# Copying the four-block table from the main table in memory, once per image, instead of writing it from SBUF tile by tile

**Profiler page.** The page is one execution under the profiler, slowest core; times in us unless marked ns, Lnnn a source line. Parts: engine busy times, 40 slices in busy tenths (PEclk is TensorE's granted clock), DMA queues, the critical chain, the costliest instruction groups (busy, mean ns, idle before and its releaser), DMA issues.

```text
span 3011.3 us, 70459 instructions
## 1 busy us (share of the span) xinstructions
PE 2310.5 (77%) x21314; PEld 1755.0 (58%) x21314; DVE 2063.8 (69%) x3755; ACT 888.6 (30%) x1404; POOL 1247.0 (41%) x1158
## 2 busy tenths in 40 slices
PE   3656596388768976997698859885989598949977
PEld 2333242275756675666566756674767477647765
DVE  6999507654696659766876686667766776767755
ACT  1333004214223421442143214431343133423222
POOL 0000002167535643564366425542665265524561
PEclk9878797589989988999799979997999799979989
DMA  4100110322411231123222231213221322141220
GB/s 110 42 28 28 46 56 1 116 56 60 136 44 50 53 114 57 48 62 95 75 55 54 75 96 48 57 52 115 52 58 51 121 56 51 46 129 43 52 59 14
DMA packets 142471, 192.68 MB, mean 64 GB/s; under 512 B 39392, under 2 KB 107342, under 8 KB 139838
## 3 DMA queue, kind: packets, MB, share of 16 engines
q0 software_dynamic: 42960, 99.63, 12.9%
q1 hardware_dynamic: 89696, 83.38, 8.5%
q10 hardware_dynamic: 9278, 3.81, 0.7%
HBM read 122.80 MB, written 63.93 MB: 62 GB/s over the span
## 4 chain that ended last, share of the span: by engine, by line
PE 54%; DVE 20%; issue 13%; SPq 4%; ACT 4%; DMA 2%; POOLq 2%; POOL 1%; DVEq 1%; ACTq 0%
PE psum L690 14%; PE psum L707 14%; PE psum L584 7%; PE psum L568 5%; PE psum L530 4%; SPq L383 4%; PE psum L671 3%; PE psum L593 2%; DMA block_table<-arena 2%; ACT arena L877 1%; DVE arena L1319 1%; PE psum L549 1%; ACT arena L882 1%; PE psum L660 1%; DVE arena L1393 1%
## 5 line engine op out<-in xcount | busy, mean ns | idle before, releaser
L437 POOL DMA_INDIRECT arena<-corner_table,arena x1011 | 1074.6, 1063 | 428.8 <-issue 413.6
L1393 DVE TENSOR_TENSOR arena<-arena 128x1152 f32<-128x1152 f32 x448 | 581.9, 1354 | 99.6 <-POOLq L422 49.3
L707 PE MATMUL psum<-arena 128*128 128x128 f16 x9216 | 552.7, 223 | 94.3 <-issue 56.0
L690 PE MATMUL psum<-ident,arena 128*128 128x128 f32 x4608 | 578.2, 280 | 39.2 <-DVE arena L1393 37.5
L707 PEld LDWEIGHTS psum<-arena 128*128 128x128 f16 x9216 | 545.2, 100 | 104.0 <-issue 103.4
L690 PEld LDWEIGHTS psum<-ident,arena 128*128 128x128 f32 x4608 | 522.0, 146 | 59.7 <-issue 59.2
L448 POOL DMA_INDIRECT arena<-block_table,arena x127 | 151.7, 1195 | 800.3 <-issue 800.3
L877 ACT ACTIVATE arena<-psum,biasT,w1scale 128x512 f32<-128x512 f32 x512 | 354.5, 782 | 38.4 <-PE psum L568 37.4
L921 ACT ACTIVATE arena<-psum 128x384 f16<-128x384 f32 x192 | 94.1, 490 | 882.8 <-PE psum L660 882.8
L584 PE MATMUL psum<-arena,w 128*64 128x512 f32 x1024 | 247.9, 605 | 0.0
L1366 DVE TENSOR_SCALAR arena<-arena,pixel 128x1152 f16<-128x1152 f16 x512 | 225.4, 516 | 3.5 <-ACT arena L921 3.5
(11 more groups left out here) (239 smaller groups left out, 2993.5 us busy)
## 6 DMA issues: line engine op xcount, KB each, us to landing
corner_table<-arena SPq DMA_DIRECT2D x64, 448.0 KB
block_table<-arena SPq DMA_DIRECT2D x208, 128.0 KB
arena<-c_dft SPq DMA_DIRECT2D x16, 1024.0 KB, 4.7
arena<-corner_table,arena POOLq DMA_INDIRECT x1011, 3.2
arena<-L_ffn_W ACTq DMA_DIRECT2D x4, 512.0 KB
out_dram<-X SPq DMA_DIRECT2D x8, 256.0 KB, 3.9
block_table<-arena SPq DMA_DIRECT2D x16, 127.0 KB
arena<-block_table,arena POOLq DMA_INDIRECT x127, 3.5
```

Of the source, the lines that this page charges most:

```text
L437: pool.indirect_dma_start(out=ring[:, slot, k, :], out_offset=None, in_=table_rows_of[parity], in_offset=bass.IndirectOffsetOnAxis(ap=ista ...
L690: mm = nc.tensor.matmul(P_TA[g // 4][:, g % 4 * P:(g % 4 + 1) * P], prod[:, slot, k, :], ident[:, :], start=(k == 0), stop=(k == K - 1), i ...
L707: mm = nc.tensor.matmul(P_PICK[p][:, k * P:(k + 1) * P], onehot[:, i, p * PCOLS + k * P:p * PCOLS + (k + 1) * P], tab16[:, part, g, i, :], ...
L1393: V.tensor_tensor(prod[:, slot].rearrange("p k (q c) -> p (k q) c", q=4), ring[:, place].rearrange("p k (q c) -> p (k q) c", q=4), weights ...
```

**Timings so far.**

| | us |
|---|---|
| median of 3 runs | 3020.82 (3019.62 to 3021.33) |
| profiled execution, its own time | 3013.02 |
| its span in the trace | 3011.3 |
| TensorE busy (matmul) | 2310.5 (77%) |
| VectorE busy | 2063.8 (69%) |
| GpSimd busy | 1247.0 (41%) |
| ScalarE busy | 888.6 (30%) |
| mean granted TensorE clock | 0.899 |
| device memory read / written | 122.80 MB / 63.93 MB |

**Reference program.**

```python
v = (x @ v_w + v_b).reshape(b_, h_, w_, G, C)
deform = (x @ qd_w + qd_b).reshape(b_, h_, w_, G, K, 2)
scale = (x @ qs_w).reshape(b_, h_, w_, G, K, 1) + dscale
deform = (deform + prior) * jax.nn.sigmoid(scale) * MAX_SCALE
weights = (x @ qw_w + qw_b).reshape(b_, h_, w_, G, K)
# gather(y, x): v at the pixel, 0 outside the image
samp = gather(y0, x0) * (wy0 * wx0)[..., None] + gather(y0, x0 + 1) * (wy0 * wx1)[..., None] \
     + gather(y0 + 1, x0) * (wy1 * wx0)[..., None] + gather(y0 + 1, x0 + 1) * (wy1 * wx1)[..., None]
out = jnp.einsum('bhwgkc,bhwgk->bhwgc', samp, weights)
out = out.reshape(b_, h_, w_, G * C) @ out_w + out_b
```

**Change tried.** The four shifted writes per tile are gone from the loop over tiles. Instead SyncE waits until all eight tiles of the image's main table have landed, and then issues four copies from `corner_table` to `block_table`, one per shift, each of all 991 rows (991 x 2 groups x 512 B). The buffers' semaphores now count one write per tile (16) instead of five (80), and the gathers wait for a new semaphore of the copies, `p_block`, instead of those of the buffers.

```diff
-TABLE_WRITES = 16 * 5
...
+        p_block = sem("p_block")
...
                     sp.dma_start(tables[parity][i], vt[i % VT].rearrange("p g q c -> p (g q c)")).then_inc(p_tab[i % VT], 16)
-                    for r, shift in enumerate(SHIFTS):
-                        first, end = max(0, i * P - shift), min(BASES, (i + 1) * P - shift)
-                        sp.dma_start(block_tables[parity][first:end, :, r, :],
-                                     vt[i % VT][first + shift - i * P:end + shift - i * P, 0:GA].rearrange("p g q c -> p g (q c)")
-                                     ).then_inc(p_tab[i % VT], 16)
+                for n in range(VT):
+                    wait_alone(sp, p_tab[n], 16 * (T // VT) * (b + 1))
+                blocks = tables[parity].rearrange("n p (g r) -> (n p) g r", g=GD)
+                for r, shift in enumerate(SHIFTS):
+                    sp.dma_start(block_tables[parity][:, :, r, :], blocks[shift:shift + BASES, 0:GA, :]).then_inc(p_block, 16)
...
             def gathers(b, parity):
-                for s in range(VT):
-                    wait_alone(pool, p_tab[s], TABLE_WRITES * (T // VT) * (b + 1))
+                wait_alone(pool, p_block, 16 * KC * (b + 1))
                 wait_alone(pool, p_mask, b + 1)
...
# ScalarE, before a buffer is refilled (VectorE likewise, with wait_alone)
-                        act.wait_ge(p_tab[i % VT], TABLE_WRITES * (T // VT * b + i // VT))
+                        act.wait_ge(p_tab[i % VT], 16 * (T // VT * b + i // VT))
...
# VectorE, at the end of samples
                 for n in range(2, VT):
-                    wait_alone(dve, p_tab[n], TABLE_WRITES * (T // VT) * (b + 1))
+                    wait_alone(dve, p_tab[n], 16 * (T // VT) * (b + 1))
```

More of the change, by code:

```diff
@@ L402, in _ @@
             for s in range(VT):
-                sp.wait_ge(p_tab[s], TABLE_WRITES * B * T // VT)
+                sp.wait_ge(p_tab[s], 16 * B * T // VT)
+            sp.wait_ge(p_block, 16 * KC * B)
         @block.gpsimd
@@ L1230, in samples @@
                     if i >= VT or not isinstance(b, int):
-                        wait_alone(dve, p_tab[i % VT], TABLE_WRITES * (T // VT * b + i // VT))
+                        wait_alone(dve, p_tab[i % VT], 16 * (T // VT * b + i // VT))
                     dve.wait_ge(p_v, 2 * (T * b + i) + 2)
```

**Outcome.** Slower: a run takes 33.2% more time than it did.

The changed kernel takes 4023.37 us (median of 4, 4018.93 to 4029.38) against 3020.22 us for the kernel before (median of 4) on the same chip: a ratio of 1.3325 (95% interval 1.33 to 1.335), a third slower. That is 1003 us more, 125 us for each of the 8 images. The profiled execution spans 4017.2 us at a mean granted TensorE clock of 0.80.

The account below looks back on a forecast made before the run. The prediction took sampling-stage transfers to be the limit, with TensorE, which sets the end, waiting behind them. 3021 - 96 (shorter buffer waits) + 6 (first image's copy) = 2931 us, with 2895 to 2975 us eight times in ten.

Parts of the forecast that it names:

- the duration of the copy: After an image's last main-table write, copying 4.1 MB needs 13.6 us, or 27 us if reading and writing both count.
- the index work before the mask: Work before the gathers start, 559.3 to 588.5 us in the first image, into which the copy was to roughly fit.
- The rival that was named: Block-table copy: 512 B pieces at a fifth of the rate, 70 to 100 us, about 3080 us; slower had chance 0.08.
- The estimate that follows a late start: In the slow case every image's gathers start late and TensorE waits 15 to 25 us each.
- The size of the gain from taking the writes out of the loop: Sampling stage: of about 14.5 us buffer wait per image, 2 to 3 stay and 12 go, 96 us over 8 images.
- The charge of 6 us for the first image: Added once, because the first image's copy has no further slack behind the mask, unlike later images.
- The reason given for that gain: Sampling-stage transfers were the limit, DMA engines 98% busy at 299 GB/s; the change more than halves the bytes behind each buffer.
- the buffer wait: In sampling, tile i+4 waits for all five writes of tile i before refilling its buffer, about 14.5 us per image.

**Why the prediction was wrong.**

**The main cause.** Each copy from table to table has 991 rows in its outermost dimension, and 991 is prime. Such a copy ran on a single DMA engine of the 16, as the shares show. The four copies of the first image took 191.3 us from the first issue to the first gather, at a mean DMA share of 0.07 and 22 GB/s, and every later image had such a delay. The gathers start only when the copy has landed, so GpSimd waited 1454.7 us in total, 182 us an image, and VectorE and TensorE behind it, 133.1 and 131.9 us in the second image. With nothing changed but each copy cut into 976 rows (a multiple of 16) and 15, the first image's copies took at most 16.5 us and the kernel 2923.43 us, 1100 us less, which is more than the whole loss. Cut into 982 rows (twice a prime) and 9, they ran at a share of 0.14 and took 97.7 us, and the kernel 3281.6 us. The Trainium skill states the rule, in "DMA: Bandwidth & Descriptors", section "Why a DMA increments its semaphore by 16 and not by 1": such a transfer uses the largest number of engines, at most 16, that divides the slowest dimension of both sides. By that rule 991, 982 and 976 rows give 1, 2 and 16 engines, and the shares of 0.07, 0.14 and 0.74 to 0.89 agree.

**The step that failed: the duration of the copy.** The prediction took 4.1 MB at the 299 GB/s of the sampling stage, 13.6 us, or 27 us with reading and writing counted, and concluded that it fits into the index work before the mask. That rate belonged to transfers of mostly 128 rows, spread over the 16 engines (DMA share 0.98). The price of a piece of 512 B was no problem: 7928 pieces (4 x 991 x 2) in 191.3 us are 24.1 ns each, 21.2 GB/s on one engine, while in the kernel before, at a DMA share of 0.98, each engine moved on average 299 / 16 = 18.7 GB/s. Once spread, the copy took at most 16.5 us, so the sum's 13.6 us was a good estimate for a copy of another shape. The duration was wrong by a factor of 12 to 14, because a rate of 16 engines was applied to a transfer on one.

**The rival that was named had the wrong mechanism and half the size.** The prediction's slow case was pieces of 512 B that move from memory to memory at a fifth of the rate, 70 to 100 us of copy and about 3080 us. The pieces were no slower than those before, 21.2 GB/s on one engine against 18.7; the copy took 191 us. The estimate that follows a late start was too low as well: it allowed only 15 to 25 us an image. In the second image the gathered tiles in hand and the work between hid about 40 of the 173.3 us, and the rest came through. With the copy at 97.7 us (982 and 9 rows) the kernel already took 3281.6 us, 358 us or 45 an image more than with the spread copy.

**The size of the gain from taking the writes out of the loop came out near, in part by luck.** Forecast was 12 us an image, 96 us, less 6 once for the first image's copy. With the copies spread, VectorE's wait for the buffers is 6.2 us in the whole run and ScalarE's 4.8, where they were 119.5 and 114.9 for the block table, and the kernel is 94.9 us below the kernel before (2923.43 against 3018.35). The wait itself fell by more than forecast, 113.3 us or 14.2 an image; why 18 us of that did not reach the end was not looked into, nor was the cost of the spread copies measured by itself. The first image's mask at 577.9 against 585.9 shows the first sampling stage done 8 us earlier. The charge of 6 us for the first image was needless: the copy ended before 560, the mask came at 577.9.

**The reason given for that gain holds only in part.** The prediction put the buffer wait down to bytes. The kernel before had the same flaw in small: the first and last tile of each image write 127 and 95 rows beside 128 and 96, and from 532 to 536 us, with the first tile's writes under way, the DMA share was 0.07 at 20 GB/s. The first tile's four writes kept SyncE's queue 7.12 us in the first image, a middle tile's 2.54 us. With only these odd writes cut to multiples of 16 and 15, the kernel before went from 3018.35 to 2993.56 us and VectorE's wait from 119.5 to 95.2 us. So a fifth of the wait was shape, and 24.8 us, a quarter of the 94.9 that the forecast put down to fewer bytes, are gained with all the bytes still written. Whether the rest comes from bytes or from the number of writes was not run by itself; a DMA share of 0.92 at 302 GB/s during it speaks for bytes, and the change removes both.

**What was there to be seen.** The diff wrote `[:, :, r, :]` over 991 rows where there had been pieces of at most 128, and the trace before already had unusual rows: one hand-over of a block write took 4734 ns where the median is 631, the first four writes of an image kept SyncE's queue 7.12 us and those of a middle tile, with more rows, 2.54, and the DMA share fell to 0.07 for 4 us right there.

**What to carry to other kernels.**

Before a measured GB/s is applied to a new transfer, compare its outermost row count with that of the transfers that were measured: here 991, 982 and 976 rows meant DMA shares of 0.07, 0.14 and 0.74 to 0.89. A copy of an awkward count can be cut into a multiple of 16 and a short rest, two issues instead of one. In a profile, look for a mean DMA share near one sixteenth (0.07 here) in a stretch where everything waits, and for issues that keep their queue for tens of us.

**What the runs showed of the hardware that was not expected.**

- A transfer that one DMA engine carries holds up the transfers behind it in the issuing queue. In the changed kernel SyncE handed over the first copy of an image in 0.75 us and the second, right behind it, in 45.2 us, about as long as one copy ran (191.3 / 4 = 48 us); over the run the median is 46.6 us, and 1.0 us for the pieces of 976 and 15 rows. With 982 and 9 rows the large piece went in 0.76 us and the piece of 9 rows behind it took 21.8 us. So a long hand-over points at the transfer before it. In the kernel before this cost time too: the second tile's main write went out at 536.44 us, and with the first tile's odd writes cut at 534.26. The first two copies of the changed kernel, then the first two pieces in the kernel with 982 and 9 rows (start, us):

```profile
L385 SPq DMA_DIRECT2D block_table<-corner_table x2: 747/22998/45249, 543.7 to 544.5; - x2
...
543.67 0.76 SPq L386
...
544.48 21.82 SPq L386
```

- The granted clock of TensorE stood at 0.50, the lower of its two levels (1.2 of 2.4 GHz), through the 80 us without work, and was 0.67 in the 20 us after the gathers came back, against 1.00 in the 10 us before the copy; over the run it was 0.80, and 0.91 with the copies spread. TensorE's busy time did not grow with that (2299.3 us against 2310.5 before): the loss is in the waits.
- Copying memory to memory in 512 B pieces at 243 to 255 GB/s beside VectorE's index work did not lengthen VectorE's own work: VectorE's busy time was 2063.8 us with the spread copies and 2063.8 us before.
